# Pair sums of a three-layer interaction kernel: one full-precision product per tile becomes three products of rounded parts

### What does this kernel compute?

```python
def _cin_layer(X0, Xi, W, b):
    H = W.shape[0]
    F0_, Fi = (X0.shape[1], Xi.shape[1])
    Wr = W.reshape(H, F0_, Fi)
    return jnp.einsum('hjk,bjd,bkd->bhd', Wr, X0, Xi) + b[None, :, None]
X0 = embedded_features            # [1024, 39, 16]
Ws = [(W0, b0), (W1, b1), (W2, b2)]   # 128 rows out of each layer
Xi = X0
res = []
for W, b in Ws:
    Xi = _cin_layer(X0, Xi, W, b)
    res.append(Xi.sum(axis=2))
return jnp.concatenate(res, axis=1)
```

### What does the change do?

The pair sums are taken with a high (rounded) and a low part of x2 and of the field rows: three fp32r products into the same bank in place of one fp32 product. ScalarE rounds x2 of the tile before, ahead of its weighing of chunk 6, and GpSimd takes the low part after its third addition. Once in a step, in its third tile (for step 0 in the first), the field rows of the next step are split in the same way, and 16 transfers from SBUF place the parts on two diagonals, where 8 transfers from HBM placed one. The last tile's low part is taken by VectorE. Two weight buffers share the room of the outputs.

```diff
+        x2_h = [sb(f"x2_h{p}", [P, HID], F32R) for p in range(2)]
+        x2_l = [sb(f"x2_l{p}", [P, HID], F32R) for p in range(2)]
...
             def place_diag(g):
-                for b in range(TILE_B):
-                    rows = slice(b * EMB, (b + 1) * EMB)
-                    sp.dma_start(diag[g % 2][rows, :, b, :],
-                                 x_row[g * P + b * EMB:g * P + (b + 1) * EMB, :, :]).then_inc(s_diag[g % 2], 16)
+                sp.wait_ge(s_xnl, g + 1)
+                for diag, parts in ((diag_h, xn_h), (diag_l, xn_l)):
+                    for b in range(TILE_B):
+                        rows = slice(b * EMB, (b + 1) * EMB)
+                        sp.dma_start(diag[g % 2][rows, :, b, :].bitcast(F32),
+                                     parts[rows, :, :].bitcast(F32)).then_inc(s_diag[g % 2], 16)
...
-                pe.wait_ge(s_x2, tile + 1)
+                pe.wait_ge(s_x2l, tile + 1)
...
-                pe.matmul(pair_ps[:, :, :], x2[tile % 2][:, :], diag[par][:, t, :, :],
-                          start=True, stop=True).then_inc(s_pair, 1)
+                split_matmul(pair_ps[:, :, :], x2_h[tile % 2][:, :], x2_l[tile % 2][:, :],
+                             diag_h[par][:, t, :, :], diag_l[par][:, t, :, :], True, True).then_inc(s_pair, 1)
...
+            def round_xn(g):
+                act.wait_ge(s_xn[g % 2], 16 * (g // 2 + 1))
+                if g > 0:
+                    act.wait_ge(s_diag[(g - 1) % 2], DIAG_LOADS * ((g - 1) // 2 + 1))
+                act.activation(xn_h[:, :, :], xn[g % 2][:, :, :], ACT.Copy).then_inc(s_xnh, 1)
+            def round_x2(tile):
+                act.wait_ge(s_x2, tile + 1)
+                if tile >= 2:
+                    act.wait_ge(s_pair, tile - 1)
+                act.activation(x2_h[tile % 2][:, :], x2[tile % 2][:, :], ACT.Copy).then_inc(s_x2h, 1)
...
+                    if c == XN_AT and tile == 0:
+                        round_xn(0)
+                    if c == XN_AT and t == 2 and g + 1 < NSTEPS:
+                        round_xn(g + 1)
+                    if c == SPLIT_AT and tile >= 1:
+                        round_x2(tile - 1)
...
+            dve.wait_ge(s_x2h, NTILES)
+            dve.tensor_tensor(x2_l[par][:, :], x2[par][:, :], x2_h[par][:, :].bitcast(F32),
+                              ALU.subtract).then_inc(s_x2l, 1)
...
+            def low_x2(tile):
+                pool.wait_ge(s_x2h, tile + 1)
+                pool.tensor_tensor(x2_l[tile % 2][:, :], x2[tile % 2][:, :], x2_h[tile % 2][:, :].bitcast(F32),
+                                   ALU.subtract).then_inc(s_x2l, 1)
...
+                    if k == 2 and tile >= 1:
+                        low_x2(tile - 1)
+                    if k == 2 and tile == 0:
+                        low_xn(0)
+                    if k == 2 and tile % TILES == 2 and tile < LAST_STEP:
+                        low_xn(tile // TILES + 1)
```

More of the change, by code:

```diff
@@ L79 @@
 LAST_STEP = NTILES - TILES
-PAIR_AT, SAVE_AT = 4, 6
+PAIR_AT, SAVE_AT, SPLIT_AT, XN_AT = 4, 6, 6, 4
 R_FROM, R_CHUNKS = CHUNKS + 8, 6
@@ L139, in cin_kernel @@
         x_ps = psum("x_ps", [P, STEP])
-        w0_a = sb("w0_a", [P, ZT, HID])
-        w0_b = sb("w0_b", [P, ZT, HID])
         w0_h = sb("w0_h", [P, ZT, HID], F32R)
@@ L155, in cin_kernel @@
         xn = [sb(f"xn{p}", [P, TILES, JX]) for p in range(2)]
-        diag = [sb(f"diag{p}", [P, TILES, TILE_B, JX]) for p in range(2)]
+        xn_h = sb("xn_h", [P, TILES, JX], F32R)
+        xn_l = sb("xn_l", [P, TILES, JX], F32R)
+        diag_h = [sb(f"diag_h{p}", [P, TILES, TILE_B, JX], F32R) for p in range(2)]
+        diag_l = [sb(f"diag_l{p}", [P, TILES, TILE_B, JX], F32R) for p in range(2)]
         x1_h = [sb(f"x1_h{p}", [P, STEP], F32R) for p in range(2)]
@@ L170, in cin_kernel @@
         out2 = sb("out2", [P, BATCH])
+        w0_a = out1[:, 0:ZT * HID].rearrange("p (g m) -> p g m", m=HID)
+        w0_b = out2[:, 0:ZT * HID].rearrange("p (g m) -> p g m", m=HID)
         s_w0_in = sem("s_w0_in")
@@ L208, in cin_kernel @@
         s_x2 = sem("s_x2")
+        s_x2h = sem("s_x2h")
+        s_x2l = sem("s_x2l")
+        s_xnh = sem("s_xnh")
+        s_xnl = sem("s_xnl")
         s_pair = sem("s_pair")
@@ L223, in cin_kernel @@
         CHAIN = NA + 1
-        DIAG_LOADS = 16 * TILE_B
+        DIAG_LOADS = 16 * 2 * TILE_B
         FIRST_SLOTS = (0, 2, 5, XSLOTS)
@@ L261, in _ @@
                 load_x(1, FIRST_SLOTS[q], FIRST_SLOTS[q + 1], s_second[q])
-            sp.wait_ge(s_clear, 2)
+            sp.wait_ge(s_clear, 4)
             sp.wait_ge(s_warm, 1)
-            place_diag(0)
             for g in range(NSTEPS):
@@ L277, in _ @@
                     load_xn(g + 1)
-                    if g > 0:
+                    if g == 0:
+                        place_diag(0)
+                    else:
                         sp.wait_ge(s_pair, TILES * g)
@@ L351, in _ @@
             pe.wait_ge(s_clear, 1)
-            zeros = diag[0][:, :, :, :].rearrange("n t b j -> n (t b j)")
+            zeros = diag_h[0][:, :, :, :].bitcast(F32).rearrange("n t b j -> n (t b j)")
             for _ in range(WARM):
@@ L493, in _ @@
                         save_pair(tile - 2)
+                    if c == XN_AT and tile == 0:
[4 more added lines that the diff above has]
+                        round_x2(tile - 1)
                     weigh(tile, c)
             save_pair(NTILES - 2)
+            round_x2(NTILES - 1)
             save_pair(NTILES - 1)
@@ L643, in _ @@
             dve.wait_ge(s_chain, CHAIN * last - (last - LAST_STEP) + NA)
-            dve.wait_ge(s_pair, last - 1)
+            dve.wait_ge(s_x2l, last - 1)
             dve.tensor_tensor(x2[par][:, :], acc_d[par][:, 0, :], acc_a[par][:, 0, :], ALU.add).then_inc(s_x2, 1)
+            dve.wait_ge(s_x2h, NTILES)
+            dve.tensor_tensor(x2_l[par][:, :], x2[par][:, :], x2_h[par][:, :].bitcast(F32),
+                              ALU.subtract).then_inc(s_x2l, 1)
             dve.wait_ge(s_out0, NSTEPS)
@@ L656, in add, with low_xn @@
                 return pool.tensor_tensor(out_, in0, in1, ALU.add)
-            for par in range(2):
-                pool.memset(diag[par][:, :, :, :], 0.0).then_inc(s_clear, 1)
+            def low_x2(tile):
+                pool.wait_ge(s_x2h, tile + 1)
+                pool.tensor_tensor(x2_l[tile % 2][:, :], x2[tile % 2][:, :], x2_h[tile % 2][:, :].bitcast(F32),
+                                   ALU.subtract).then_inc(s_x2l, 1)
+            def low_xn(g):
+                pool.wait_ge(s_xnh, g + 1)
+                pool.tensor_tensor(xn_l[:, :, :], xn[g % 2][:, :, :], xn_h[:, :, :].bitcast(F32),
+                                   ALU.subtract).then_inc(s_xnl, 1)
+            for diag in diag_h + diag_l:
+                pool.memset(diag[:, :, :, :].bitcast(F32), 0.0).then_inc(s_clear, 1)
             pool.wait_ge(s_first[0], 16)
@@ L688, in _ @@
                 if tile >= 2:
-                    pool.wait_ge(s_pair, tile - 1)
+                    pool.wait_ge(s_x2l, tile - 1)
                 add(x2[par][:, :], acc_a[par][:, 0, :], acc_a[par][:, 1, :],
```

### What did one profiled run look like?

One profiled execution on the slowest core, in us unless ns is written; L12 is line 12 of the kernel. 1 busy time (PEld: TensorE's weight loads), 2 busy tenths in 40 slices (PEclk: granted clock), 3 DMA queues, 4 the chain that ended last, 5 costly groups with the idle time before them and its releaser, 6 DMA issues.

```text
span 1176.2 us, 20545 instructions
## 1 busy us (share of the span) xinstructions
PE 1163.3 (99%) x5344; PEld 955.2 (81%) x5344; DVE 1010.1 (86%) x2986; ACT 913.9 (78%) x2975; POOL 915.2 (78%) x906
## 2 busy tenths in 40 slices
PE   7999999999999999999999999999999999999998
PEld 4888888888888888888888888888888888888887
DVE  6999996999879997899978999689996999969984
ACT  5888886888768887788867888588885888858873
POOL 4888885888868887688867888688885888858884
PEclk8999999999999999999999999999999999999999
DMA  8322221122221122221222211222211222202001
GB/s 315 145 87 87 87 86 37 53 87 87 87 81 28 67 87 87 84 74 26 78 87 84 87 60 36 81 87 84 87 48 43 87 86 85 87 4 87 7 1 54
DMA packets 33125, 89.73 MB, mean 76 GB/s; under 512 B 22128, under 2 KB 26480, under 8 KB 28784
## 3 DMA queue, kind: packets, MB, share of 16 engines
q1 hardware_dynamic: 32432, 87.91, 21.0%
q10 hardware_dynamic: 576, 0.53, 0.1%
HBM read 86.84 MB, written 1.57 MB: 75 GB/s over the span
## 4 chain that ended last, share of the span: by engine, by line
PE 98%; DVE 1%; DMA 1%; ACT 0%; issue 0%; SPq 0%; DVEq 0%; ACTq 0%
PE y L296 25%; PE y L294 25%; PE y L295 25%; PE third L345 6%; PE third L334 6%; PE x_ps L294 4%; PE x_ps L296 4%; PE x_ps L295 4%; DMA xa<-x_all 1%; PE x_ps L307 1%; DVE acc_d L548 0%; DVE z_l L516 0%; ACT z_h L403 0%; DVE z_h L516 0%; DVE x_l L522 0%
## 5 line engine op out<-in xcount | busy, mean ns | idle before, releaser
L656 POOL TENSOR_TENSOR acc_a<-acc_a,prod 128x512 f32<-128x512 f32 x508 | 659.0, 1297 | 184.3 <-ACT prod L433 147.6
L433 ACT ACTIVATE prod<-y,xn 128x128 f32<-128x128 f32 x2032 | 583.3, 374 | 188.4 <-PE y L296 171.2
L548 DVE SCALAR_TENSOR_TENSOR acc_d<-y,xn,acc_d 128x128 f32<-128x128 f32 x2192 | 619.2, 342 | 74.6 <-PE y L296 71.8
L294 PE MATMUL y<-w_h,x_h 128*128 128x512 f32 (+1 forms) x1280 | 531.6, 415 | 1.6 <-DVE x_l L522 1.6
L296 PE MATMUL y<-w_h,x_l 128*128 128x512 f32 (+1 forms) x1280 | 498.0, 389 | 0.0
L295 PE MATMUL y<-w_l,x_h 128*128 128x512 f32 (+1 forms) x1280 | 497.5, 389 | 0.0
L294 PEld LDWEIGHTS y<-w_h,x_h 128*128 128x128 f32 x1280 | 241.4, 189 | 57.0 <-DVE x_l L522 1.9
L295 PEld LDWEIGHTS y<-w_l,x_h 128*128 128x128 f32 x1280 | 241.9, 189 | 56.2
L296 PEld LDWEIGHTS y<-w_h,x_l 128*128 128x128 f32 x1280 | 240.9, 188 | 50.3
L433 ACT ACTIVATE acc_a<-y,xn 128x128 f32<-128x128 f32 x512 | 146.9, 375 | 38.9 <-PE y L296 34.1
L403 ACT ACTIVATE z_h<-z 128x512 fp32r<-128x512 f32 (+1 forms) x220 | 133.5, 607 | 9.3 <-DVE z L505 6.1
(11 more groups left out here) (46 smaller groups left out, 543.9 us busy)
## 6 DMA issues: line engine op xcount, KB each, us to landing
xa<-x_all SPq DMA_DIRECT2D x30, 2304.0 KB, 8.7
diag<-x_row SPq DMA_DIRECT2D x256, 10.0 KB, 2.1
xn<-x_row SPq DMA_DIRECT2D x32, 80.0 KB, 8.1
w_s<-w SPq DMA_DIRECT2D x1, 2496.0 KB, 15.2
pair<-w SPq DMA_DIRECT2D x9, 256.0 KB, 10.9
xa<-x_all SPq DMA_DIRECT2D x2, 1024.0 KB, 12.3
xa<-x_all SPq DMA_DIRECT2D x2, 768.0 KB, 10.0
out<-out SPq DMA_DIRECT2D x3, 512.0 KB, 2.6
```

The lines of the kernel that those rows point to most:

```text
L294: pe.matmul(out_, w_h, m_h, start=start, stop=False)
L433: last = act.activation(dst[:, s, :], y[bank][:, s, :], ACT.Copy, scale=xn[g % 2][:, t, CJ * c + s:CJ * c + s + 1])
L548: step = dve.scalar_tensor_tensor(out=acc, in0=y[bank][:, s, :], scalar=x, in1=acc if f else b1_row[:, :], op0=ALU.mult, op1=ALU.add)
L656: return pool.tensor_tensor(out_, in0, in1, ALU.add)
```

### What were the times without the change?

| what | value |
| --- | --- |
| time, median of 3 | 1178.1 us (1177.98 to 1178.43) |
| profiled execution, own time | 1178.04 us |
| its span | 1176.2 us |
| granted TensorE clock, mean | 0.996 |
| share of the chain that ended last | PE 98%, DVE 1%, DMA 1% |
| pair sums: TensorE instructions | 256 for 128 tiles, mean 434 ns |
| layer 1, 512 columns: TensorE instructions | 3 x 1152, means 394 to 424 ns |

### Faster or slower?

New time over old: 0.9926, so faster.

The changed kernel takes 1169.76 us (median of 4 runs, 1169.19 to 1170.1) against 1178.26 us before (1177.98 to 1179.05): ratio 0.9926, 95% interval 0.9914 to 0.9938. That is 8.5 us faster, inside the predicted range, with 10 us forecast. The profiled execution took 1170.1 us with a span of 1168.3 us, 7.9 us less than the span before; the granted clock was 0.996 in both.

A forecast was written before the change was run, and what follows sets the result against it. The prediction took TensorE, busy for 99% of the span, to bound the kernel. Its terms were 1178 - 14 (pair sums) + 3 (waits) + 1 (end) = 1168 us, 8 times in 10 between 1163 and 1177.

The forecast's parts named there:

- The change saves about 0.11 us in each of 128 tiles: 14 us.: Pair sums on TensorE: one fp32 product of 0.55 us becomes three products of 320 columns taking 0.44 us.
- I take off 3 us for such waits: Waits in the tiles: ScalarE's copy and rounding precede its fourth weighing, and VectorE has less room; 3 us lost.
- Both stay under 86% busy. In most tiles that is hidden.: ScalarE and GpSimd: added work of about 0.3 to 0.5 us a tile each is mostly hidden behind TensorE.
- the late banks that the prediction feared: ScalarE's copy and rounding delay bank release, four banks leaving a few tenths of slack; on the slower side 6 us.
- At the end ... 1 us more: Kernel end: x2 has two further steps of about 0.29 us each, and GpSimd's low part precedes its last additions.
- The strongest way to the other side: TensorE: unhidden 0.19 us weight loads make three passes 0.57 us; late banks add 6 us: 1186 us; slower 0.10.

### Why was the prediction right, and where its sizes were off?

The main cause is that three products of rounded parts with 320 columns hold TensorE for 0.44 us, and one fp32 product of the same shape for 0.54 us, on the engine that was busy for 99% of the span. Over 126 tiles this takes 12.6 us out of the profiled span. With the fp32 product put back and all other parts of the change kept, the kernel took 1180.95 us against 1169.76 us: the products alone are worth 11.2 us.

- "The change saves about 0.11 us in each of 128 tiles: 14 us." The mechanism held, and this is the term that was mis-sized. The new time came out as read from the neighbouring products of 384 and 512 columns (0.145 us a product). The old one was read from a single place as 0.55 us; the mean of 119 pair sums at their usual time is 0.540 us. So a tile saves 0.100 us, 12.8 us over 128 tiles. When two times of half a microsecond are subtracted, one reading at two digits isn't enough.
- "I take off 3 us for such waits", of ScalarE's late release of banks and of VectorE. The size held (late pair sums took 3.4 us more than before), the reason did not. For ScalarE's banks layer 1 started late in one place, by 0.33 us. 1.7 us were the first pair sum, which waited for 16 transfers that can be issued only once the first field rows are split; with that split made earlier, so that the transfers began 4.5 us sooner, this wait was gone, but the other late starts grew from 2.4 to 2.8 us and the kernel took 1169.06 us, a gain no larger than the spread of the runs. The rest was GpSimd's low part of x2, which came late: with it left out, the late starts behind the first fell from 2.4 to 0.6 us, as much as the kernel before has, though the time (1169.23 us) hardly moved.
- "Both stay under 86% busy. In most tiles that is hidden." The shares were right (81% and 85%), and for ScalarE the reading was too. For GpSimd it was not: nearly all its free time lies around the layer-2 groups (the runs of small products after 16 tiles), where its accumulating additions wait for ScalarE's products (67.9 us, 33 waits; before, 147.6 us and 135 waits). In a stretch of 105 us between the groups it was busy for 96.9 us, and the profile shows no wait there; before the change it was busy for 88.2 us of the same stretch. One more instruction of 0.42 us in each tile made the kernel 50.7 us longer: about half of that at late pair sums, and about half in layer 1, where ScalarE released banks late because its rounding waited for GpSimd's x2. So the late banks that the prediction feared do come, through GpSimd, once it has more to do. The change used up GpSimd's slack almost exactly: with those 0.42 us more a tile the kernel took 1220.43 us, 42 us more than before the change.
- "At the end ... 1 us more": 0.9 us measured. The two further steps make up 0.67 us of it (the last pair sum starts 1.02 us after x2 begins to be formed, before 0.35 us); with GpSimd's low part left out the end was 0.2 us shorter.
- The strongest way to the other side, weight loads of 0.19 us that can't be hidden behind 0.15 us of product, did not come: the products start 0.14 to 0.15 us apart.

By terms of the span: -12.6 + 3.4 + 0.9 + 0.4 (all else) = -7.9 us, as in the profile, against -10 forecast. Most of the 0.4 us is the one late start of layer 1. How much each kind of late start is worth in the time is open below about 1 us: the runs of one kernel differ by as much.

### What carries over to other kernels?

Price a change to the busiest engine by the starts of its products, over many of them, and not by recorded durations or idle times: a pair sum that took 0.58 us in place of 0.44 showed no idle time at all. Judge the engine that gets the extra work by its busy time in the stretch where it has least room, not by its share of the whole span: 85% over the span was a full engine between the layer-2 groups. One way to find out is to give it a little more work: where the time follows one to one, nothing is left there.

### What did the runs show of the hardware?

GpSimd was full at 92% of a stretch in the profile's busy time (96.9 of 105 us, with and without 0.42 us more work a tile); between dependent additions its timeline has gaps of about 0.1 us, as from 297.03 to 297.10 and from 297.84 to 297.98. Its additions of two tensors took 1309 ns for 512 elements a partition and its subtractions 465 ns for 128, or 844 ns for the 384 between. The Trainium skill, "GPSIMD Engine Reference", section 3.1, gives about 2.6 cycles an element at 1.2 GHz for such an operation, by which 384 elements would take 832 ns (an estimate from the page); the trace agrees.

An fp32 product of 320 columns is two instructions and held TensorE for 0.540 us; a product of rounded parts held it for 0.147 us, so three are cheaper by a fifth. The Trainium skill, "FP8 and Floating Point Precision", section "TensorE Precision Notes", says that true fp32 is four passes through the array; 0.540 us is 3.7 times 0.147 us, so the sizes fit, but no run here shows the passes one by one.
